# Expert stages with eight places for fetched rows, another order of fetches on GpSimd, and a later last residual sum

## The edit

- G gets four further places (G4), in the room that `gl`, `li` and `sg` give up: `gl` and `sg` have one buffer in place of three, `li` two. Eight semaphores follow the fetches in place of four; a fetch waits until the tile eight before it has been turned.
- Fetches 7 to 10 are issued ahead of the loop, turns 0 to 15 issue the fetch of tile a + 11, turns 16 to 27 issue only eight fetches (none in turns 17, 20, 23 and 26), and from turn 28 on the fetch is that of tile a + 7 again. The number of fetches stays at 71 a stage.
- GpSimd's `residual` of the last batch moves from turn 7 to turn 40, and the store of its result to DRAM, on SyncE, moves behind later loads.
- Elsewhere three pairs of semaphores are merged, which makes room for the four new ones (not shown).

```diff
+NEXT = {a: a + 11 for a in range(16)}
+NEXT.update({a: 27 + i for i, a in enumerate(x for x in range(16, 28) if x % 3 != 2)})
+NEXT.update({a: a + 7 for a in range(28, NS - 7)})
...
-        d_g, f_x = [sem(f"d_g{i}") for i in range(4)], sem("f_x")
+        d_g, f_x = [sem(f"d_g{i}") for i in range(8)], sem("f_x")
...
-            if a > 3:
-                e.wait_ge(f_x, NS * ph + a - 3)
+            if a > 7:
+                e.wait_ge(f_x, NS * ph + a - 7)
             rows = hD[ph][0:K1 * N] if a < L1 else hD[ph]
-            e.indirect_dma_start(Gs[ph][:, a % 4], None, rows, bass.IndirectOffsetOnAxis(
-                ap=idx[:, a:a + 1], axis=0)).then_inc(d_g[a % 4], 16)
+            e.indirect_dma_start(Gs[ph][a % 8], None, rows, bass.IndirectOffsetOnAxis(
+                ap=idx[:, a:a + 1], axis=0)).then_inc(d_g[a % 8], 16)
...
-                gl, li, sg, ac = (b(n, [128, 3, HID]) for n in ("gl", "li", "sg", "ac"))
+                gl, sg, li = b("gl", [128, HID]), b("sg", [128, HID]), b("li", [128, 2, HID])
+                ac = b("ac", [128, 3, HID])
+                G4 = b("G4", [128, 4, D])
...
-                Gs.append(G)
+                Gs.append([G[:, i] for i in range(4)] + [G4[:, i] for i in range(4)])
...
-                        e.wait_ge(d_g[a % 4], 16 * (ph * ((NS + 3 - a % 4) // 4) + a // 4 + 1))
+                        e.wait_ge(d_g[a % 8], fetched(ph, a))
...
-                            i = e.transpose(o[:, kc * 128:(kc + 1) * 128], G[:, a % 4, kc * 128:(kc + 1) * 128], ident)
+                            i = e.transpose(o[:, kc * 128:(kc + 1) * 128], Gs[ph][a % 8][:, kc * 128:(kc + 1) * 128], ident)
...
-                        if a > 2:
-                            e.wait_ge(v_ac, T0 + a - 2)
-                        e.activation(sg[:, a % 3], gl[:, a % 3], ACT.Sigmoid, scale=ALPHA).then_inc(a_sg, 1)
+                        if a:
+                            e.wait_ge(v_ac, T0 + a)
+                        e.activation(sg[:], gl[:], ACT.Sigmoid, scale=ALPHA).then_inc(a_sg, 1)
...
+                        e.tensor_scalar(gl[:], o[:, 0:HID], LIMIT, None, ALU.min).then_inc(v_gl, 1)
+                        e.tensor_scalar(li[:, a % 2], o[:, HID:2 * HID], LIMIT, -LIMIT, ALU.min, ALU.max).then_inc(v_gl, 1)
                         e.wait_ge(v_gl, g0 + 2)
-                        e.scalar_tensor_tensor(li[:, k], li[:, k], 1.0, gl[:, k], ALU.add, ALU.mult).then_inc(v_gl, 1)
+                        e.scalar_tensor_tensor(li[:, a % 2], li[:, a % 2], 1.0, gl[:], ALU.add, ALU.mult).then_inc(v_gl, 1)
...
+                    for a in range(7, 11):
+                        gather(e, ph, q, a)
                     for a in range(NS):
-                        if a + 7 < NS:
-                            gather(e, ph, q, a + 7)
+                        if a in NEXT:
+                            gather(e, ph, q, NEXT[a])
                         if 16 <= a < 28 and a % 3 != 0:
                             put_ids(e, ph, BL, (a - 16) - (a - 16 + 1) // 3)
                         if a == 2:
                             deviation(1, BL)
                             mean_square(BL)
-                        elif a == 7:
+                        elif a == 40:
                             residual(BL)
                         if a:
                             scatter(a - 1)
...
-                    store(BL)
+                    store_h(BL)
                     if last:
 
-                        e.wait_ge(q.p_xs, NB)
-                        e.wait_ge(q.d_r, 16 * NB)
+                        e.wait_ge(q.d_r, 16 * (NB - 1))
                         for bt in range(NB):
                             if bt == NB // 2:
                                 fetch_ids(e, ph, 1)
+                                store_r(BL)
+                                e.wait_ge(q.d_r, 16 * NB)
...
+                            elif n == 8:
+                                store_r(BL)
```

More of the change, by code:

```diff
@@ L156, in program @@
         d_cst, v_set, d_gw = sem("d_cst"), sem("v_set"), sem("d_gw")
-        d_wo = sem("d_wo")
+        d_wo, d_tab = sem("d_wo"), sem("d_tab")
         d_w1s, p_w1, d_w1o, d_w, d_w2 = (sem(n) for n in ("d_w1s", "p_w1", "d_w1o", "d_w", "d_w2"))
@@ L317, in program, with fetched @@
         Gs = []
+        def fetched(ph, a):
+            return 16 * (ph * ((NS + 7 - a % 8) // 8) + a // 8 + 1)
         def gather(e, ph, q, a):
@@ L480, in attention_a @@
             v_q, v_v, v_kd, p_xb = (sem(n) for n in ("v_q", "v_v", "v_kd", "p_xb"))
-            v_gw, v_w1 = sem("v_gw"), sem("v_w1")
-            d_tab, p_qs = sem("d_tab"), sem("p_qs")
+            v_w1, p_qs = sem("v_w1"), sem("p_qs")
             with c:
@@ L694, in gate_logits @@
                         if bt == 0:
-                            e.wait_ge(v_gw, 4)
+                            e.wait_ge(v_w1, 4)
                         for kc in range(2):
@@ L1001, in gate_norm @@
                         e.tensor_tensor(gw[:], gw[:], nw[:].rearrange("p (k a) -> p k a", a=1).broadcast_to([128, 2, E]),
-                                        ALU.mult).then_inc(v_gw, 1)
-                        e.tensor_scalar(gw0[:], gw0[:], nw0[:, 0:1], None, ALU.mult).then_inc(v_gw, 1)
+                                        ALU.mult).then_inc(v_w1, 1)
+                        e.tensor_scalar(gw0[:], gw0[:], nw0[:, 0:1], None, ALU.mult).then_inc(v_w1, 1)
                         e.wait_ge(d_b0, 48)
-                        e.tensor_scalar(first_rows, first_rows, nw0[0:E, 0:1], None, ALU.mult).then_inc(v_gw, 1)
-                        e.wait_ge(v_gw, 2)
+                        e.tensor_scalar(first_rows, first_rows, nw0[0:E, 0:1], None, ALU.mult).then_inc(v_w1, 1)
+                        e.wait_ge(v_w1, 2)
                         e.tensor_tensor(gw[:], gw[:], gw0[:].rearrange("p (a k) -> p a k", a=1).broadcast_to([128, 2, E]),
-                                        ALU.subtract).then_inc(v_gw, 1)
+                                        ALU.subtract).then_inc(v_w1, 1)
                     def norm_w1(i, kc):
@@ L1165, in split_w1 @@
                         raw, H = stage[:].rearrange("p a b -> p (a b)"), W1h[:, k % W1_STAY]
-                        e.wait_ge(v_w1, 2 * i + 2)
+                        e.wait_ge(v_w1, 2 * i + 6)
                         e.tensor_copy(H, raw).then_inc(p_w1, 1)
@@ L1247, in sync, with store_h, store_r @@
                 def sync(e):
-                    def store(bt):
+                    def store_h(bt):
                         e.wait_ge(q.h_in, bt + 1)
                         e.dma_start(hDv[0][bt], hh[:]).then_inc(q.d_h, 16)
+                    def store_r(bt):
                         e.wait_ge(q.p_xs, bt + 1)
@@ L1292, in sync @@
                         if bt:
-                            store(bt - 1)
+                            store_h(bt - 1)
+                            store_r(bt - 1)
                         if bt and bt + 2 < NB:
@@ L1317, in sync @@
                     e.wait_ge(q.m_v, 64)
-                    return store, None
+                    return store_h, store_r
             return (tensor, scalar, vector, gpsimd, sync), q
@@ L1331, in attention_b @@
             a_v, v_rp, p_rf, p_lo = sem("a_v"), sem("v_rp"), sem("p_rf"), sem("p_lo")
-            d_tab, d_yg, v_cb = sem("d_tabb"), sem("d_yg"), sem("v_cb")
+            d_yg, v_cb = sem("d_yg"), sem("v_cb")
             a_yw, p_cb = sem("a_yw"), sem("p_cb")
@@ L1860, in rope @@
                         if u == 0 and j == 0:
-                            e.wait_ge(d_tab, 16)
+                            e.wait_ge(d_tab, 32)
                         if u:
@@ L2102, in store_r @@
                         e.dma_start(rDv[1][bt], xl[:]).then_inc(q.d_r, 16)
-                    def store(bt):
-                        store_h(bt)
-                        store_r(bt)
                     e.wait_ge(q_a.m_y, 2 * NB)
@@ L2131, in sync @@
                             fetch(e, bt + 2)
+                        store_h(bt - 1)
                         if bt < NB - 1:
-                            store(bt - 1)
-                        else:
-                            store_h(bt - 1)
+                            store_r(bt - 1)
                         if bt + 2 < NB:
                             fetch_x(e, bt + 2)
-                    return store, store_r
+                    return store_h, store_r
             return (tensor, scalar, vector, gpsimd, sync), q, (first_turn, first_sum, first_normal, first_deviation)
@@ L2433, in act @@
                     def act(a):
-                        k, o = a % 3, up_bank(a)
-                        g0 = 3 * (T0 + a)
+                        o, g0 = up_bank(a), 3 * (T0 + a)
                         e.wait_ge(f_up, T0 + a + 1)
-                        e.tensor_scalar(gl[:, k], o[:, 0:HID], LIMIT, None, ALU.min).then_inc(v_gl, 1)
-                        e.tensor_scalar(li[:, k], o[:, HID:2 * HID], LIMIT, -LIMIT, ALU.min, ALU.max).then_inc(v_gl, 1)
```

(8 more changed lines are left out.)

## The program it belongs to

```python
x = x + attn_a(layernorm(x))          # 16 heads of 64, causal
x = x + ffn(layernorm(x))
x = x + attn_b(layernorm(x))          # 8 heads of 128, causal, rotary
x = x + ffn(layernorm(x))

def ffn(x):                           # E=8 experts, 2 chosen per token
    h = x * rsqrt(mean(x * x) + eps) * norm_w
    logits = h @ gate_w.T + gate_b
    vals, idx = top_k(logits, 2)
    wts = softmax(vals)
    t1 = h @ mlp1_w[e].T + mlp1_b[e]                    # 256 -> 512
    act = min(glu, 7) * sigmoid(1.702 * min(glu, 7)) * (clip(lin, -7, 7) + 1)
    y = act @ mlp2_w[e].T + mlp2_b[e]                   # 256 -> 256
    return sum over the two chosen experts of wts * y
```

## The kernel as it stood

| | |
|---|---|
| time, median of 3 | 2224.01 us (2222.0 to 2225.83) |
| the profiled execution | 2221.34 us, its span 2218.4 us |
| PE busy | 2065.1 us (93%) |
| DVE busy | 1521.1 us (69%) |
| ACT busy | 1440.1 us (65%) |
| POOL busy | 1306.2 us (59%), 1458 instructions |
| fetches of rows (L330) | 142 on POOL, 146.2 us, mean 1030 ns |
| scatters of results (L2556) | 142 on POOL, 144.5 us, mean 1018 ns |
| small scatters of token numbers (L312) | 128 on POOL, 128.2 us, mean 1001 ns |
| mean granted TensorE clock | 0.982 of full speed |

### Profiler output for the unedited kernel

The page is one execution under the profiler, slowest core; times in us unless marked ns, Lnnn a source line. Parts: engine busy times, 40 slices in busy tenths (PEclk is TensorE's granted clock), DMA queues, the critical chain, the costliest instruction groups (busy, mean ns, idle before and its releaser), DMA issues.

```text
span 2218.4 us, 37495 instructions
## 1 busy us (share of the span) xinstructions
PE 2065.1 (93%) x11382; PEld 1631.3 (74%) x11382; DVE 1521.1 (69%) x4369; ACT 1440.1 (65%) x3755; POOL 1306.2 (59%) x1458
## 2 busy tenths in 40 slices
PE   7899999999999999797898999999999999788895
PEld 6677777777777776576776787887878877576774
DVE  8768686868686858375666667566676665646567
ACT  5868686868686868343444778767787576633334
POOL 5655464646464655566665556657676565556563
PEclk9999999999999999998999999999999999999998
DMA  4320020101010000523351101001010001534337
GB/s 156 134 101 29 1 30 1 30 1 30 1 30 1 20 1 31 167 98 86 96 162 53 39 10 39 29 20 48 10 39 29 1 20 42 187 75 103 95 122 253
DMA packets 59642, 134.39 MB, mean 61 GB/s; under 512 B 12916, under 2 KB 30996, under 8 KB 58424
## 3 DMA queue, kind: packets, MB, share of 16 engines
q1 hardware_dynamic: 41720, 94.68, 13.0%
q0 software_dynamic: 17728, 37.32, 6.6%
HBM read 83.59 MB, written 48.40 MB: 59 GB/s over the span
## 4 chain that ended last, share of the span: by engine, by line
PE 72%; DVE 11%; issue 6%; ACT 5%; another core or an unknown queue 3%; POOL 1%; DMA 1%; SPq 0%; ACTq 0%; DVEq 0%; POOLq 0%
PE bank L656 5%; PE bank L2285 5%; PE bank L638 5%; PE bank L1574 5%; PE bank L678 5%; PE bank L1554 5%; PE bank L623 3%; PE bank L624 3%; PE bank L1539 3%; PE bank L2259 2%; PE bank L2261 2%; PE bank L1454 2%; PE bank L1456 2%; PE bank L1455 2%
## 5 line engine op out<-in xcount | busy, mean ns | idle before, releaser
L1177 POOL TENSOR_TENSOR P<-P,rc 128x128 f32<-128x128 f32 (+3 forms) x512 | 354.8, 724 | 340.0 <-DVE rc L983 339.8
L975 DVE CUSTOM_DVE_ANT_0 P<-bank,tab 128x512 f32<-128x512 f32 (+3 forms) x512 | 241.5, 485 | 105.0 <-PE bank L624 101.3
L806 ACT ACTIVATE P<-P,mn 128x128 f32<-128x128 f32 (+3 forms) x512 | 281.7, 552 | 34.6 <-DVE mn L975 31.0
L817 ACT COPY PT<-bank 128x512 f32<-128x512 f32 (+1 forms) x384 | 194.0, 516 | 106.3 <-PE bank L638 97.0
L2025 POOL TENSOR_TENSOR rf<-rp 128x512 f32<-128x512 f32 x128 | 164.0, 1282 | 136.1 <-DVE rp L1866 127.5
L2032 POOL TENSOR_TENSOR q<-rf,q 128x512 fp32r<-128x512 f32 x128 | 162.9, 1295 | 127.3 <-ACT q L1676 125.7
L638 PE MATMUL bank<-cst,P 128*128 128x128 f32 x1280 | 206.8, 276 | 15.8 <-POOL P L1177 9.6
L2556 POOL DMA_INDIRECT yD<-Yf,place x142 | 144.5, 1018 | 121.8 <-ACT Yf L2363 92.8
L623 PE MATMUL bank<-q 128*128 128x512 f32 (+3 forms) x512 | 184.4, 371 | 20.6 <-DVE mn L975 11.7
L330 POOL DMA_INDIRECT Gf<-hD,idx x142 | 146.2, 1030 | 76.2 <-issue 36.5
L638 PEld LDWEIGHTS bank<-cst,P 128*128 128x128 f32 x1280 | 152.5, 141 | 43.9 <-POOL P L1177 13.1
(11 more groups left out here) (265 smaller groups left out, 5840.5 us busy)
## 6 DMA issues: line engine op xcount, KB each, us to landing
hD<-hh SPq DMA_DIRECT2D x16, 512.0 KB
yg<-yD SPq DMA_DIRECT2D x14, 512.0 KB, 4.4
X<-in_x SPq DMA_DIRECT2D x8, 512.0 KB, 4.5
stage<-in_w SPq DMA_DIRECT2D x8, 512.0 KB, 3.7
w1hD<-W1A SPq DMA_DIRECT2D x8, 512.0 KB
w1lD<-stage SPq DMA_DIRECT2D x8, 512.0 KB
rD<-xn SPq DMA_DIRECT2D x8, 512.0 KB
W1lf<-w1lD SPq DMA_DIRECT2D x1, 4096.0 KB
```

The source lines that it names most:

```text
L806: i = e.activation(ps, ps, ACT.Exp, bias=mn[:, pb, t:t + 1], scale=-1.0, accum_out=rs[:, pb, t:t + 1])
L817: e.copy(PT[:, h % 2, PTO[cs[0]]:PTO[cs[0]] + w], bank[4 + n % 2][:, 0:w]).then_inc(q.a_pt, 1)
L975: e.tensor_tensor_reduce(out=P[:, pb, OFF[t]:OFF[t] + w], in0=score(h, t), in1=tab[:, 512 - w:512], scale=-SLOPES[h % 16], scalar=3e38, op ...
L1177: i = e.tensor_tensor(ps, ps, rc[:, h % 3, t:t + 1].broadcast_to([128, w]), ALU.mult)
```

## Timing with the edit

Change in run time: +0.3%.

The change made the kernel slower: 2232.17 us (median of 16; 2228.36 to 2236.67) against 2226.77 us for the kernel before, timed beside it (median of 16; 2221.71 to 2230.21). The ratio is 1.003 with a 95% interval of 1.002 to 1.0039. The profiled execution took 2236.52 us, near the top of its range; that of the kernel before (2221.34 us) lies at the bottom of its own.

What follows compares the result with a forecast made beforehand. It took TensorE to set the time in an expert stage, about 2.8 us a tile. Savings of 2.5 us a stage for fetches and 0.5 for the residual sum, 6 us in all, gave 2224 to 2218 us, range 2209 to 2228.

Steps and rivals of the forecast that it cites:

- The gain in the crowded turns: Turns 16 to 27: GpSimd's 32 issues, 41 us against TensorE's 34; moving four fetches out saves 2.5 us a stage.
- the wait for the copy into Y: TensorE's wait, 12.1 us in the second stage, about 7 in the first: what can be won, mostly ordinary round trip.
- GpSimd's count: Turns 16 to 27: 32 issues of 1.28 us make 41 us, so GpSimd falls behind TensorE by up to 7 us.
- The four fetches ahead of the loop cost nothing: Stage start: GpSimd waits 13.6 us for turned tiles in the second stage; eight places remove that, so four issues are free.
- The remote wait of 6.71 us: Crowded turns: ScalarE stood 6.71 us with input ready, GpSimd had caught up; a remote cause the change doesn't touch.
- The later residual sum: Residual sum moved away from turn 7: claimed to save 0.5 us a stage.
- The single buffers add no wait: Single buffers of gl and sg: no added wait, since VectorE's order already enforces the same sequence.
- The strongest way to the other side: Denser fetches at the start, or the later store, add one more pause like 6.71 us: 2231 us; slower had chance 0.17.

## Looking back

### Why the prediction was wrong

**The main cause.** The change takes away more than room. With four places, the fetches of tiles 4 to 7 waited until TensorE had turned tiles 0 to 3, and these waits cut GpSimd's issues at the start of each stage into groups with pauses of about 2 us. With eight places the waits are gone, and GpSimd issues 18 or 19 indirect DMAs in one series. Toward its end and just behind it TensorE's work and results come late. From the first fetch to scatter 14 the stages took 95.1 and 94.9 us where they had taken 85.3 and 86.4, which is more than turns 14 to 28 gave back; with only the waits of fetches 4 to 7 put back it was 84.2 and 88.4. These few waits took the changed kernel from 1.003 of the kernel before (2232.17 against 2226.77 us, 5.4 us slower) to 0.9962 (2225.81 against 2234.49 us for the kernel before beside it, 8.7 us faster). That one condition decides the sign.

The kernels side by side, both expert stages added (us). "Old waits" means that a fetch waits until the tile four before it has been turned; the old order has no fetch ahead of the loop beyond tile 6 and one in each turn. TensorE's pauses are its idle times over 0.15 us from the first fetch to scatter 14; a series is of indirect DMAs less than 0.6 us apart.

| kernel | ratio | first fetch to scatter 14 | TensorE's pauses in it | scatter 14 to 28 | longest series |
|---|---|---|---|---|---|
| before | 1 | 171.8 | 20.6 | 114.7 | 12 |
| before, residual sum late | 0.9998 | 174.4 | 19.7 | 114.0 | 12 |
| changed, old order of fetches and old waits | 1.0008 | 172.9 | 21.0 | 116.4 | 12 |
| changed, old waits on fetches 4 to 7 alone | 0.9962 | 172.6 | 20.5 | 105.9 | 11 |
| changed | 1.003 | 190.0 | 32.4 | 102.1 | 19 |
| changed, residual sum early | 1.0017 | 186.5 | 25.9 | 104.9 | 18 |
| changed, old order of fetches | 1.0057 | 184.6 | 27.6 | 115.6 | 17 |
| changed, four fetches moved to turns 4 to 13 | 1.0064 | 200.2 | 38.0 | 103.3 | 17 |

Every kernel with the waits at the start took 172 to 174 us there, every one without them 185 to 200.

**The gain in the crowded turns: the direction was right, the reason only in part, and the size too small.** For turns 16 to 27, the crowded ones, in which GpSimd also issues eight small scatters, the prediction counted 32 issues of 1.28 us against 34 us of TensorE and gave the removal of four issues 2.5 us a stage. From scatter 14 to scatter 28 the stages took 50.3 and 51.8 us in place of 57.8 and 56.9: 7.5 and 5.1 us less. Each kernel with the new order shows it (50.3 to 53.5 us), each with the old order doesn't (56.6 to 58.6 us).

The gain didn't come from the wait for the copy into Y, by which the prediction measured it: that was 6.8 us in these turns of both stages before and 6.1 us after. Nor was GpSimd's count the limit: 36 issues of 1.28 us are 46 us, and the 14 turns took 57. TensorE's pauses in them fell from 22.5 to 15.3 us, and its busy time for the same matmuls from 92.2 to 86.7 us, since its granted clock stood at the lower level (1.2 in place of 2.4 GHz) for 6.8 us in place of 23.9. The clock had no term in the prediction. How it follows a pause is seen in the kernel before: TensorE stood still from 1007.7 to 1012.7 us, the granted clock was at the lower level from 1010.4 to 1020.6 us, and a matmul of one form took 0.55 us there where it had taken 0.37:

```profile
1003.52 0.37 PE L2283 MATMUL bank<-BRf,on 128*128 128x256 f32 x1
...
1014.90 0.55 PE L2283 MATMUL bank<-BRf,on 128*128 128x256 f32 x1 [1.53 <-ACT Yf L2363]
```

**The four fetches ahead of the loop cost nothing, since GpSimd waits there anyway: this is the step that failed.** It read 13.6 us of GpSimd's waiting for turned tiles as free time that eight places would release, and put the loss of these waits at nothing. Up to scatter 14 it cost 9.7 and 8.5 us. A wait of an engine off the critical path was pacing the DMAs. The four fetches themselves cost little: with the waits back and the fetches left ahead of the loop the stages took 172.6 us to scatter 14, with the waits and the old order 172.9. Without the waits they may add 5 us (190.0 against 184.6).

**The remote wait of 6.71 us isn't touched by the change: the reading failed here too.** In the crowded turns ScalarE once waited 6.71 us with its input ready. The prediction saw that GpSimd had caught up behind that wait and took the cause to be foreign. In the kernel before, the wait ends at 1012.20 us, and an unbroken series of 12 indirect DMAs, the longest of the first stage, ends at 1012.4 us. All starts of consumers were compared with the ends of what they consume, in both expert stages: of TensorE's results, 19 first products (to VectorE) and 32 turned activations (to ScalarE) reached their reader over 1 us late in the kernel before, 132 us in all; of the results of ScalarE and VectorE for each other, for TensorE and for GpSimd none did. So it is what TensorE hands on that comes late, its results or its reports of them, though its matmuls in the trace, whose ends are modelled, mostly look on time. And the change did touch it: between scatter 14 and scatter 28 of both stages this lateness is 47 us in the kernel before and 35 in the kernel after, and 43 to 51 in all kernels with the old order against 33 to 37 with the new.

Of the 40 late results over 1.5 us in the kernel before, 34 (85%) reach their reader between 0.5 us before and 1.5 us behind the last issue of a series of six or more; of all moments of the expert stages only 11% lie there. In the kernel after it is 31 of 44 (70%), in the six others 53 to 69%. This alone doesn't say which comes first, since GpSimd must also stop when TensorE's results stay away. A likely order is a circle: a series holds TensorE up, the copy into Y fails to come, GpSimd waits for it, the series ends and TensorE goes on. The two runs with the waits put back (1.0057 to 1.0008, 1.003 to 0.9962) show that breaking the series shortens the stage; the circle as a whole is argued. One number stands against it as the full account: with the waits on fetches 4 to 7 the lateness up to scatter 14 of both stages was still 30 us, against 36 in the changed kernel and 11 in the kernel before. What fell was TensorE's pauses, from 32.4 to 20.5 us.

By the Trainium skill, page "SBUF — State Buffer", section "Who interferes with whom", "DMA never contends with a compute engine". The page speaks of ports of SBUF, and no run here measures those. The runs show only that this isn't enough as a rule for planning: nothing but waits ahead of indirect DMAs changed, and the time moved by 0.5 and 0.7%. What holds TensorE up, whether the making of descriptors, their transfers, something that its instructions need, or merely the moment at which the DMAs meet its other work, stays open. No kernel was run with the fetches at other moments in series of the same length, or in shorter series without the waits.

**The later residual sum saves 0.5 us a stage: nothing.** Alone in the kernel before it measured 0.9998 (0.9987 to 1.001).

**The single buffers add no wait: right, as far as the time shows.** With them, all eight places and the old waits the kernel took 1.0008 (0.9992 to 1.0023) of the kernel before, so they cost 0.2% at most.

**The strongest way to the other side** was named as denser fetches at the start delaying another engine, 2231 us; the kernel took 2232.17 us, outside the range, which ended at 2228. So the effect was thought of, but as one more pause, with a chance of 17%; it was 11.8 us more of TensorE's pauses up to scatter 14 of both stages, and it came by way of the lost waits. That the time lies so near 2231 us is in part luck: a loss of 18 us up to scatter 14 and a gain of 13 us behind it had other sizes than the prediction gave either.

### What to carry to other kernels

When a change adds buffers, ask which wait it removes and what that wait was pacing: an engine that runs ahead of the critical path without limit can slow the engine that sets the time. More places and a limit on how fast they are filled are two choices; here the new order with the old waits at the start was worth 0.4%, and without them the change lost 0.3%. Time that an engine stands still can also come back as a lower clock behind it, so a sum of issues and matmuls at full clock is too small on both sides. A wait charged to a remote cause is worth setting beside the timelines of all other engines before it is called foreign.

### What the runs showed of the hardware

- Series of indirect DMAs on GpSimd, 1.28 us from one to the next, go with late TensorE results. At the end of the series of 18 TensorE issued one or two matmuls every 1.4 us, with pauses of 0.53 to 1.03 us and nothing waited for, where it had issued 26 in 5.8 us before.
- A turned tile that TensorE's records end at 1948.6 us was seen by ScalarE at 1958.99 and by GpSimd at 1959.22 us.
- TensorE's granted clock fell behind pauses: at the lower level for 23.9 us of the crowded turns of both stages with 22.5 us of pauses, for 6.8 us with 15.3 us of pauses, and the same matmuls took 92.2 and 86.7 us.
- Five kernels with the same places, buffers and number of indirect DMAs (71 fetches and 71 scatters a stage) took from 0.9962 to 1.0064 of the kernel before, by the order and the pauses of GpSimd's issues alone.
